# Value sums of a graph-attention edge pass as 64 by 256 products instead of 32 by 128

**Profiler page.** The page is one execution under the profiler, slowest core; times in us unless marked ns, Lnnn a source line. Parts: engine busy times, 40 slices in busy tenths (PEclk is TensorE's granted clock), DMA queues, the critical chain, the costliest instruction groups (busy, mean ns, idle before and its releaser), DMA issues. The chain is left out here.

```text
span 3694.1 us, 73280 instructions
## 1 busy us (share of the span) xinstructions
PE 2922.5 (79%) x21226; PEld 2049.2 (55%) x21226; DVE 1684.5 (46%) x6125; ACT 1534.3 (42%) x4721; POOL 1902.1 (51%) x1974
## 2 busy tenths in 40 slices
PE   8688777777777776777777777777757999999999
PEld 7454444444444443444444444444436888889898
DVE  7244444444444444444444445544436554554222
ACT  5343333333333333444444444444426555554332
POOL 6345555555555555565656655656544433432222
PEclk9798888888888887887888888888878999999999
DMA  7556666666666676777677677777748666655765
GB/s 228 168 161 188 191 190 188 184 187 185 186 188 189 189 221 200 210 194 198 193 198 200 196 193 193 196 194 198 200 148 280 200 196 201 189 176 179 196 182 140
DMA packets 298048, 710.46 MB, mean 192 GB/s; under 512 B 47704, under 2 KB 144239, under 8 KB 297636
## 3 DMA queue, kind: packets, MB, share of 16 engines
q0 software_dynamic: 151104, 456.15, 45.1%
q1 hardware_dynamic: 146660, 250.89, 22.0%
HBM read 634.10 MB, written 72.76 MB: 191 GB/s over the span
## 5 line engine op out<-in xcount | busy, mean ns | idle before, releaser
L831 POOL DMA_INDIRECT e_kv<-d_kv,idx x1566 | 1494.1, 954 | 1103.0 <-issue 452.9
L1192 PE MATMUL psK<-consts,e_kv 128*128 128x128 f32 x3132 | 593.3, 317 | 214.4 <-DVE w L1061 118.6
L1192 PEld LDWEIGHTS psK<-consts,e_kv 128*128 128x128 f32 x3132 | 420.1, 162 | 319.4 <-issue 260.2
L1061 DVE COPY w<-psK 128x384 f32<-128x384 f32 x522 | 289.8, 555 | 578.5 <-remote 397.8
L1234 PE MATMUL psA<-e_kv,e_probT 128*32 128x128 f32 x6264 | 422.5, 302 | 144.3 <-issue 142.4
L905 ACT ACTIVATE e_prob<-psD,e_small 128x384 f32<-128x384 f32 x261 | 151.5, 581 | 843.3 <-DVE e_small L1094 485.8
L1088 DVE TENSOR_REDUCE e_small<-psD 128x1 f32<-128x384 f32 x261 | 145.0, 555 | 681.1 <-remote 602.2
L2316 POOL DMA_INDIRECT out<-f_y,f_whose x105 | 165.7, 1578 | 529.8 <-DVE f_y L2614 367.1
L890 ACT COPY w<-psK 128x384 f32<-128x384 f32 x522 | 248.5, 476 | 442.2 <-remote 320.8
L2777 PE MATMUL f_psY<-w,f_hT 128*128 x1680 | 396.7, 390 | 40.3 <-ACT f_hT L2387 33.6
L2387 ACT ACTIVATE f_hT<-f_psH,f_b 128x128 f32<-128x128 f32 x840 | 238.5, 369 | 424.1 <-PE f_psH L2762 353.6
(11 more groups left out here) (428 smaller groups left out, 4210.6 us busy)
## 6 DMA issues: line engine op xcount, KB each, us to landing
f_w<-in_W SPq DMA_DIRECT2D x105, 1024.0 KB
e_rows<-d_feat SPq DMA_DIRECT2D x174, 288.0 KB
e_kv<-d_kv,idx POOLq DMA_INDIRECT x1566
d_accs<-e_accs SPq DMA_DIRECT2D x348, 48.8 KB
f_xs<-d_xs SPq DMA_DIRECT2D x105, 132.5 KB
d_kv<-p_kv SPq DMA_DIRECT2D x48, 256.0 KB, 2.0
w<-in_W SPq DMA_DIRECT2D x8, 1024.0 KB
p_x<-in_x SPq DMA_DIRECT2D x49, 128.0 KB, 2.7
```

Source lines behind the costliest of these rows:

```text
L831: pool.indirect_dma_start(out=kv[g.slot][:, t, :], out_offset=None, in_=kv_dram[:, :], in_offset=bass.IndirectOffsetOnAxis(ap=idx[g.slot][ ...
L1061: dve.tensor_copy(kT[a.slot % 2][:, 0, j * GH:(j + 1) * GH], psK[:, 0, 0:GH]).then_inc(s_kTv, 1)
L1192: mm = pe.transpose(psK[:, half, t * P:(t + 1) * P], kv[a.slot][:, third * TS + t, half * P:(half + 1) * P], ident)
```

**Timings so far.**

- time, median of 3: 3,037.07 us (3,036.65 to 3,038.45)
- span of the profiled execution: 3,694.1 us
- TensorE products busy: 2,922.5 us (79%)
- VectorE busy: 1,684.5 us (46%)
- ScalarE busy: 1,534.3 us (42%)
- GpSimd busy: 1,902.1 us (51%)
- DMA, mean: 192 GB/s

**Computes.**

```python
scores = jnp.einsum('ehd,ehd->eh', Q[dst], mod_k) / D ** 0.5
seg_max = jax.ops.segment_max(scores, dst, num_segments=N)
ex = jnp.exp(scores - seg_max[dst])
denom = jax.ops.segment_sum(ex, dst, num_segments=N)
w = ex / denom[dst]
agg = jax.ops.segment_sum(w[:, :, None] * V[src], dst, num_segments=N)
```

**Patch.** The rows of the probabilities that belong to one stream are 64: two pairs of heads of 32 rows. Before, each pair of heads has a product of its own, 32 rows by the 128 V columns of that pair; a group has 3 parts x 2 streams x 2 pairs = 12 of them, and all results lie in the same 128 columns of `psA`. After, one product takes the 64 rows of a stream with all 256 V columns, 6 a group; it writes 256 columns of `psA`, and of each 32 rows only the 128 columns of their own pair are used. VectorE therefore reads the useful quarters in four additions of 32 partitions by 128 instead of one of 128 by 128, and the counts of `s_acc` go from 2 to 5 a group (`ADDS`).

```diff
+    ADDS = 2 * DC + 1
...
-                    hold(sp, s_acc, o.t * (2 * HB) + 2 * HB)
+                    hold(sp, s_acc, o.t * (ADDS * HB) + ADDS * HB)
...
-                        act.wait_ge(s_acc, (g.t - (U - 1)) * 2)
+                        act.wait_ge(s_acc, (g.t - (U - 1)) * ADDS)
...
-                    dve.tensor_tensor(pairs(acc[c.slot])[:, :, 0:HD],
-                                      psA[:, 0:2 * HD].rearrange("p (o c) -> p o c", o=2),
-                                      pairs(carried[c.slot % R][:, :])[:, :, 0:HD], ALU.add).then_inc(s_acc, 1)
+                    for s in range(2):
+                        for b in range(DC):
+                            own = slice((s * DC + b) * 32, (s * DC + b + 1) * 32)
+                            dve.tensor_tensor(pairs(acc[c.slot][own])[:, :, 0:HD],
+                                              pairs(psA[own, b * P:(b + 1) * P]),
+                                              pairs(carried[c.slot % R][own, :])[:, :, 0:HD], ALU.add
+                                              ).then_inc(s_acc, 1)
...
                     for s in range(2):
-                        for b in range(DC):
-                            own = slice((s * DC + b) * 32, (s * DC + b + 1) * 32)
-                            mm = pe.matmul(psA[own, 0:2 * HD], probT[c.slot % R][:, j, own],
-                                           kv[c.slot][:, s * TS + j, D + b * P:D + (b + 1) * P],
-                                           start=j == 0, stop=j == TS - 1, tile_position=(0, own.start))
+                        own = slice(s * HW, (s + 1) * HW)
+                        mm = pe.matmul(psA[own, 0:D], probT[c.slot % R][:, j, own],
+                                       kv[c.slot][:, s * TS + j, D:2 * D],
+                                       start=j == 0, stop=j == TS - 1, tile_position=(0, own.start))
...
-                        pe.wait_ge(s_acc, c.t * 2)
+                        pe.wait_ge(s_acc, c.t * ADDS)
```

**Effect.** The kernel now needs 3.7% more time.

The kernel after takes 3,150.23 us (median of 4, 3,138.37 to 3,158.28), the kernel before 3,036.86 us: a ratio of 1.0369, 95% interval 1.0355 to 1.0383. It is 113 us slower; the prediction of 3,042 us (3,029 to 3,115) missed it.

The account below looks back on a forecast made before the run. GpSimd's gathers were taken to bound the edge pass: 1,958 us plus 1,097 us outside gives 3,055 us, close to the timed 3,037. The change adds 261 x 0 plus some 5 us: 3,042 us, range 3,029 to 3,115.

Parts of the forecast that it names:

- the gathers bound the kernel before: Edge pass: six GpSimd gathers, one every 1.25 us, take 7.5 us a group, 1,958 us over 261 groups.
- the change would cost nothing in plain groups: Groups without node work: the lengthened chain stays just under the gathers' 7.5 us, so zero is added.
- The plain loop: A plain group's chain without waits: 9.8 - 3.4, about 6.4 us, growing to 7.0 to 7.5 us.
- a few us where the early node work is interleaved: Groups with early node work: the change adds some 5 us in total.
- VectorE's four additions: Between last product and next carried sum: one sum of 0.21 us becomes four, +0.65 us a group.
- The value sums: TensorE's wider products: about 0.5 us for two streams, 0.15 us more in each of three places, +0.45 us a group.
- The other end: TensorE's 64-wide products don't overlap; the chain passes the gathers by 0.4 us a group, 3,140 us; no separate chance given.

**Why the prediction was wrong.**

The main cause: in the second half of the pass, where per-node work is interleaved with the groups, the loop of VectorE, TensorE and ScalarE that leads from one group's sums to the next had only a little room under GpSimd's gathers of the K and V rows (six a group), and the change lengthened it past them, to a mean of 8.62 us a group. With five gathers instead of six this loop shows by itself: 7.43 us a group in the kernel before, 8.57 us in the kernel after. The gathers need about 7.64 us there, an estimate (55 transfers of 1.25 us in nine groups). The loss lies almost all in these 126 or so groups: the first 126, without node work, took 956 us in the kernel after, and 949 and 957 us with one part of the change alone, while six gathers a group at 1.25 us need 945 us there, so that at most some 11 us were lost in them (an estimate). If the 113 us lie in the others, they are 0.9 us a group, close to 8.62 - 7.64.

The room was small for two reasons. VectorE and ScalarE do their part of the node work in program order, between the sums and what TensorE waits for. And once in nine groups both wait for the load of the node work's rows: in the kernel before with five gathers 12 times in 800 us, 74.0 us in all on VectorE and 84.5 us on ScalarE, and TensorE's waits for the copies of the queries that ScalarE makes came to 133.9 us, the longest 8.5 us. A group with the wait for the load took 11.6 to 15.6 us there, the others 6.64 us in the mean; in the kernel after with five gathers these others took 7.79 us. What the change would have cost without that wait was not tested.

How the loop runs shows the timeline of one of the longer groups without that wait in the kernel after (start us, us, engine, line, and in brackets the idle time before and what ended it):

```profile
1574.74 1.25 DVE L1117 TENSOR_TENSOR e_accs<-psA,e_carried 32x128 f32<-32x128 f32 x4 [1.96 <-ACT e_carried L921]
...
1576.24 0.47 DVE L315 SCALAR_TENSOR_TENSOR w<-w,fore_work,wq 128x256 f32<-128x256 f32 x1
...
1578.22 0.18 DVE L323 BATCH_NORM_AGGREGATE fore_mv<-fore_work 128x2 f32<-128x6 f32 x1 [0.46 <-DVE fore_work L321]
1578.43 0.56 DVE L1062 COPY w<-psK 128x384 f32<-128x384 f32 x1
...
1579.66 0.15 DVE L1087 TENSOR_TENSOR e_small<-psX,penc 128x1 f32<-128x1 f32 x1
...
1579.87 0.49 PE L1258 MATMUL psX<-e_qb,relT 128*128 128x128 f32 x2 [1.87 <-DVE e_small L1087]
...
1580.61 0.65 PE L1238 MATMUL psA<-e_kv,e_probT 128*64 128x256 f32 x4
...
1581.85 1.12 PE L1238 MATMUL psA<-e_kv,e_probT 128*64 128x256 f32 x4
...
1583.35 0.37 ACT L921 ACTIVATE e_carried<-psA,e_small 128x130 f32<-128x130 f32 x1 [0.92 <-PE psA L1238]
...
1583.75 1.25 DVE L1117 TENSOR_TENSOR e_accs<-psA,e_carried 32x128 f32<-32x128 f32 x4 [1.59 <-ACT e_carried L921]
```

VectorE adds the sums, then does the node work's normalization, then the copies and the small operation of line 1087 for which TensorE has waited 1.87 us; two of the three parts of the value sums follow (the last at 1.12 us instead of 0.65, at a granted clock of 0.50, which is 1.2 GHz), ScalarE scales the carried sums when they are done, and VectorE, idle for 1.59 us, adds again: 9.01 us. The four additions and the wider products lie one behind the other on this loop. In a plain group the same loop has no node work, and stays shorter than six gathers.

Point by point:

- That the gathers bound the kernel before was right for plain groups. With one gather less of six the kernel before took 2,849 us instead of 3,041, and its plain groups 6.28 us, five times 1.26; TensorE still waited 68.2 us for gathered rows in 700 us of them.
- That the change would cost nothing in plain groups was right: the kernel after needs 7.55 us for one, the pace of six gathers. The sizes behind it were not. The plain loop was taken from the stretched profile, 9.8 us less 3.4 us of waits, and was to grow from 6.4 us to between 7.0 and 7.5; with one gather less it shows at 6.40 us in the kernel after, and half of the plain groups of the kernel before took 5.53 us or less. That it came out was in part luck: a start that was too long made up for additions that were too small.
- The step that failed is the term "a few us where the early node work is interleaved", put at 5 us without a reason of its own; it measured some 100 us of the 113. The loop was reckoned from a plain group and its room taken for all 261 groups. In about half of them the loop was 7.43 us in the mean before any change, and the gathers' pace there about 7.64 us.
- Two terms were too small. VectorE's four additions cost 1.07 us more, not 0.65 us. The prediction rightly gave each the time of the whole: an addition of 32 partitions takes 288 ns, one of 128 partitions 293 ns. But it counted 0.21 us for each, the time after which the small operation behind the whole addition had begun, before the addition's end. The four do not overlap like this: they take 1.25 us together, one after the other. On the partitions, the Trainium skill, "VectorE: DVE Perf Modes", section "Why `tensor_reduce` can't reduce along partition axis", calls each of the 128 partition lanes an independent pipeline along the free dimension; the trace agrees, since a quarter of the partitions saved 5 ns. The value sums cost 0.24 us more a part, not 0.15 us. The prediction's own pace, 0.43 us for 256 more columns, gives 0.22 us for the 128 columns more, not 0.15.
- The other end was named, 3,140 us, but for a wrong reason, that products of 64 columns would not overlap. They do: two of 64 by 256 take 0.59 us from start to start. Four of 32 by 128 took 0.35 us and four of 32 by 384 took 0.78 us; at that pace two streams of 256 columns come to 0.57 us side by side and to 1.0 us one behind the other (estimates). The Trainium skill, "TensorEngine Tiling (Array Packing)", section "Performance Considerations", gives two column tiles for 64 columns and four for 32. This is in line with the cost here, 0.59 us against 0.35: half as many side by side and twice the columns in each, for the same useful results.
- With the four additions alone the kernel took 3,084 us, with the wide products alone 3,050 us, against 3,041 us; with both it lost 113 us. A pace that comes from elsewhere hides the first part of any lengthening, so two parts that look cheap alone are not cheap together. With one gather of six left out they cost 80, 55 and 169 us.

**What to carry to other kernels.**

Where a kernel interleaves other work in a part of its groups, reckon the loop for a group of each kind: the room under the bounding engine that a plain group shows says nothing of the groups with more in them. To see the room of a loop that is hidden under a steady bound, lower that bound (here one gather less) and time both kernels; without this a part of a change can look like 9 us and weigh 55. Look too for waits that come once in several groups, such as a load of the interleaved work: they use up the room in the mean. Splitting an elementwise operation by partitions multiplied its time here, 1.25 us for four pieces against 0.29 us for the whole.

**What the runs showed that was not expected.**

The profiled execution of the kernel before was 657 us longer than a timed one; the spans of the kernel after and of all six variants were within 0.1% of the timed run they belong to (the kernel with four additions, which keeps the products of 32 by 128, spans 3,069.1 us, timed at 3,070.95). So the long waits in the profile of the kernel before, such as the 4.97 us that VectorE's maximum over the scores waited, seem to belong to that one profile; why it was stretched is not known. A profile without them, that of the kernel before with five gathers, shows 7.43 us a group beside the node work, which the stretched one could not.
